# Spread names for blank records, and staging that waits for the last token rows

## What was changed

`prepare` writes a name into each of the 54 blank records of a partition: record j of partition p gets row 56j + p of `h_tab` (`FILL_STEP` is (3200 - 128) // 54 = 56) in place of row 0, by one more iota on POOL, and three waits for the count of blank instructions rise by one. In `experts_top1` VectorE waits, before it stages the first part, until the last token tile (24, slot 0) has landed.

```diff
@@ prepare
         FILL = BLOCKS // 8
+        FILL_STEP = (NPAD - P) // FILL
         blank_c = t("blank_c", [P, FILL, REC_C], F32)
...
-            sp.wait_ge(s_blank, 6)
+            sp.wait_ge(s_blank, 7)
...
             pool.memset(blank_c[:, :, 1:2], -1.0).then_inc(s_blank, 1)
+            pool.iota(blank_c[:, :, 0:1].bitcast(I32), pattern=[[FILL_STEP, FILL], [0, 1]], base=0,
+                      channel_multiplier=1).then_inc(s_blank, 1)
             pool.memset(recs[:, :, :, 3:4], 0.0).then_inc(s_blank, 1)
...
-            pool.wait_ge(s_blank, 7)
+            pool.wait_ge(s_blank, 8)
...
-                    act.wait_ge(s_blank, 7)
+                    act.wait_ge(s_blank, 8)
@@ experts_top1, VectorE
             dve.wait_ge(s_one, 2)
+            last = NT - 1
+            dve.wait_ge(s_sent[last % U], 16 * (last // U + 1))
```

## The computation

```python
x = x + _L0_gnn_ref(_layernorm(x), src, dst, edge_weight, ...)   # agg = segment_sum(w * h[dst], src), h = x @ weight_l
x = x + _L0_ffn_ref(_layernorm(x)[None], ...)[0]                 # top-1 of 8 experts, capacity 489, 256 -> 1024 -> 256, relu
x = x + _L1_gnn_ref(_layernorm(x), edge_index, edge_attr_16, ...)  # attention over the edges and self loops, 4 heads of 64
x = x + _L1_ffn_ref(_layernorm(x)[None], ...)[0]                 # top-2 of 8 experts, 256 -> 512 -> 256, gelu
```

## Where the time went without the edit

| | us |
|---|---|
| median of 3 runs | 3043.75 |
| lowest and highest run | 3033.27, 3071.56 |
| profiled execution, span from first to last instruction | 2812.5 |
| median less span (what lies around the span) | 231.25 |

### Its profile

How to read it: one execution, slowest core, us unless ns; L and a number is a source line. 1 busy time by engine, 2 the same in 40 slices (tenths; PEclk the granted TensorE clock), 3 DMA queues, 4 the chain that set the end, 5 groups by cost and what they waited for, 6 DMA issues and landing times. The chain is left out here.

```text
span 2812.5 us, 59679 instructions
## 1 busy us (share of the span) xinstructions
PE 2399.4 (85%) x16218; PEld 1927.5 (69%) x16218; DVE 1882.8 (67%) x7037; ACT 1412.3 (50%) x4548; POOL 1267.2 (45%) x1290
## 2 busy tenths in 40 slices
PE   5895869998873699956999999999999999268994
PEld 3785537886641365634999999999999998146663
DVE  8585799999866343254667666666666666865545
ACT  1583004444421122234888888888888886611110
POOL 1245777777762873033544444444444441004441
PEclk9686589999996799988999999999999998568997
DMA  5503333444461454133322222222233243152124
GB/s 175 148 29 91 99 97 100 103 104 102 105 88 61 140 174 150 58 92 119 84 73 70 74 71 72 73 71 72 72 73 72 71 73 104 58 211 68 64 61 156
DMA packets 257279, 265.66 MB, mean 94 GB/s; under 512 B 143364, under 2 KB 207743, under 8 KB 256580
## 3 DMA queue, kind: packets, MB, share of 16 engines
q0 software_dynamic: 57008, 150.20, 20.0%
q1 hardware_dynamic: 196644, 108.40, 13.9%
q10 hardware_dynamic: 3312, 3.28, 0.3%
HBM read 198.47 MB, written 63.28 MB: 93 GB/s over the span
## 5 line engine op out<-in xcount | busy, mean ns | idle before, releaser
L2214 POOL DMA_INDIRECT l_rows<-xl_tab,l_ra x454 | 443.4, 977 | 570.8 <-DMA l_ra<-rec_a 479.5
L2355 DVE CUSTOM_DVE_ANT_0 l_junk<-l_ps_lb,l_pen 128x256 bf16<-128x256 f32 x908 | 331.3, 421 | 281.7 <-PE l_ps_lb L2317 281.5
L1017 POOL DMA_INDIRECT room_a<-h_tab,c_rec x432 | 440.4, 1019 | 137.0 <-issue 79.9
L1064 PE MATMUL c_ps<-room_a 128*128 128x256 f32 x864 | 310.6, 449 | 94.2 <-DVE room_a L1346 51.6
L1064 PEld LDWEIGHTS c_ps<-room_a 128*128 128x128 f32 x864 | 161.3, 211 | 193.7 <-DVE room_a L1346 126.2
L1034 ACT ACTIVATE s_cum<-iota_f,c_row_f 128x128 f32<-128x128 f32 x391 | 122.8, 389 | 313.5 <-PE c_ps_s L1102 208.0
L2287 PE MATMUL l_ps_ag<-l_val,l_hot 128*128 128x260 f32 x908 | 256.5, 405 | 0.5 <-issue 0.5
L2252 ACT ACTIVATE l_val<-l_rows,l_val 128x64 f32<-128x64 f32 x908 | 241.7, 337 | 7.4
L2242 ACT ACTIVATE room_a<-room_a,l_cexp x908 | 241.2, 345 | 0.9 <-issue 0.8
L2277 PE MATMUL l_bank_l<-g_att_d,l_rz 128*128 128x4 f32 x1816 | 240.4, 253 | 0.3 <-ACT l_rz L2264 0.3
L2317 PE MATMUL l_ps_lb<-ident,l_ls 128*128 128x128 f32 x1816 | 235.2, 273 | 0.0
(11 more groups left out here) (574 smaller groups left out, 5607.3 us busy)
## 6 DMA issues: line engine op xcount, KB each, us to landing
m_w<-in_L_ffn_w SPq DMA_DIRECT2D x16, 1024.0 KB, 7.3
rec_a<-room_a SPq DMA_DIRECT2D x114, 102.0 KB
l_ra<-rec_a SPq DMA_DIRECT2D x227, 51.0 KB, 2.1
e_w<-in_L_ffn_W SPq DMA_DIRECT2D x16, 512.0 KB, 11.9
l_rows<-xl_tab,l_ra POOLq DMA_INDIRECT x454
room_a<-h_tab,c_rec POOLq DMA_INDIRECT x432, 2.8
xrr_tab<-q_xrr SPq DMA_DIRECT2D x25, 256.0 KB, 2.0
f_xrr<-xrr_tab SPq DMA_DIRECT2D x5, 1280.0 KB, 13.2
```

What stands on the lines that cost most here:

```text
L1017: pool.indirect_dma_start(rows[:, u, :], None, K["h_tab"], bass.IndirectOffsetOnAxis(ap=rec[:, n % RSLOTS, k, 0:1].bitcast(I32), axis=0)). ...
L1064: pe.matmul(ps[s % NB][:, :], hot[:, u, :], rows[:, s % RU, :], start=True, stop=True).then_inc(s_agg, 1)
L2214: pool.indirect_dma_start(rows[:, u, j, :], None, K["xl_tab"], bass.IndirectOffsetOnAxis(ap=ra[:, u, j, A_SRC:A_SRC + 1].bitcast(I32), axi ...
L2355: dve.tensor_tensor_reduce(junk[:, h, :], ps_lb[:, h, :], pen[:, v3, :], 1.0, -3.0e38, ALU.add, ALU.max, tmax[:, v3, h:h + 1]).then_inc(S[ ...
```

## Expected

Gathers queued on the DMA engines were taken to bound the convolution's end, and staging to hinder the token sends. -10.9 + 4.7 = -6.2 us made the span 2806.3; with some 231 us around it, 3037.5 us, range 3015 to 3058.

## Measured

The edit saved 0.6% of the run time.

| | kernel before | changed kernel |
|---|---|---|
| median of 19 runs each, us | 3043.75 | 3028.27 |
| lowest and highest, us | 3033.27, 3071.56 | 3006.58, 3048.23 |
| profiled execution: span, mean granted clock | 2812.5, 0.899 | 3034.8, 0.874 |

The ratio of the times is 0.994, 95% interval [0.992, 0.996]: some 18 us less, where 6 were forecast. To that extent it is luck that the time lies inside the range.

What follows compares the result with a forecast made beforehand.

Steps and rivals of the forecast that it cites:

- until the tail the convolution goes at POOL's pace: Convolution: POOL issues one gather each 1.25 us and sets the speed; only the end hangs on queued gathers.
- some 231 us lie around it up to the median 3043.75, and the change does not touch them: Base of the sum: time outside the 2812.5 us profiled span, added unchanged to reach the forecast time.
- Edit 1, -10.9 us: Convolution's end: spread blank names land the last gather 10.4 us earlier, plus 0.5 from the clock.
- the hot row: Convolution's tail: 22 blank blocks' gathers all read row 0, taking 1.72 us each and filling the DMA engines.
- rival (b): Convolution's end: spread rows still meet at one memory place, leaving only +4.7 us, 3048.5 us; chance 0.15.
- cover: Convolution's end: the next stage was taken to wait on the last gather's landing, so slow gathers were not hidden.
- Edit 2, +4.7 us: Experts: VectorE's wait frees the sends, but the gain goes into waits at experts 3 and 5; net slower.
- The lead: Before expert 0: five sends unhindered by staging let TensorE start 9.1 us earlier.
- the lateness of the chain: Experts: scatter, staging and cleaning all run 0.2 + 4.5 = 4.7 us later behind the wait.
- both come before 1090.7, so only the gate counts: Expert 5: TensorE arrives before its rows under either clock estimate, so their load, 4.7 us later, decides.
- rival (a): Experts: the lead is kept because stores are not late or SP does not wait; -20.0 us, 3023.8; chance 0.15.
- the clash: Experts: part 1's staging beside part 0's scatters slows three of them, 4.5 us more.

Runs made afterwards that it cites:

- r1: The kernel before, unchanged, timed and profiled again beside itself: 3028.70 us, ratio 1.0006.
- r12: r10 with POOL's wait after every eighth scatter, not fourth, plus one after every twelfth convolution gather: 2991.12 us, ratio 0.9834 to the kernel before.
- r2: The changed kernel without VectorE's new wait, so spread names alone: 3026.51 us, ratio 1.0005 to the kernel before.
- r4: The changed kernel, unchanged, run again: 3004.24 us, ratio 0.9937 to the kernel before.
- r3: The kernel before with only VectorE's wait for the last token tile added: 3005.08 us, ratio 0.9932 to the kernel before.
- r8: The kernel before without the gathers of its 22 blank blocks: ratio 0.9979 to the kernel before.
- r5: The kernel before, with POOL starting record scatters only once ScalarE has copied expert 0's transposed rows: ratio 1.0008 to the kernel before.
- r10: r9 with POOL waiting after every fourth record scatter until these have landed: 2975.38 us, ratio 0.9838 to the kernel before.
- r9: The changed kernel with staging and cleaning alternating more evenly on VectorE and attention's weights loaded at expert 7: 2997.82 us, ratio 0.9915 to the kernel before.
- r7: The changed kernel with 6 of the 105 record scatters, one per staged part; only the expert stage is meaningful: 245.9 us.

## Looking back

### Why the prediction was right in its time and wrong in its steps

**What bounds the kernel.** That "until the tail the convolution goes at POOL's pace" is nearly true of the execution in the earlier trace rows, where the gathers wait 52.1 us in all for TensorE to free a slot, and less of r1's, where they wait 83.0 us for that and 25.2 us more with no releaser named. What slows TensorE there is not shown; ScalarE's "remote" idle time (155.7 us in r12) stands beside it. The step that failed first is the base: "some 231 us lie around it up to the median 3043.75, and the change does not touch them". 1.7 us lie around the spans of all other profiles; the rest lies inside the stages. The hint stood in the table of before: a span 221 us under the lowest of its runs, with no row that explained it.

**Edit 1, -10.9 us.** The price of the hot row held (0.89 to 1.04 of DMA share at 77 to 80 GB/s in r1) and so did the cure (0.31 in r2); rival (b), that the names don't spread, is out. The Trainium skill, DMA: Bandwidth & Descriptors, section "Latency and other measured facts", reports lost bandwidth at a row pitch of 2 MiB and hardly any at 512 KiB. The 0.31 at a step of 56 KiB agrees with it. The term failed on its cover: the gathers run up to 24 slots ahead, and 18.7 to 21.0 us of other work follow the last one with either names. Measured: +1.5, [-4, +7] us for r2.

**Edit 2, +4.7 us.** The lead (9.1, measured 9.2) and the lateness of the chain (4.7, measured 4.7) were right; that three scatters would be slow was right too, at 3.7 us in place of 4.5. The Trainium skill, SBUF — State Buffer, section "SBUF: two separate sides", has VectorE and GpSimd lock each other out of a shared port pair for a whole instruction. Read as a loss of all four wide operations this gave 6.8; the trace says 4.7, with three scatters through in that time. What failed is "both come before 1090.7, so only the gate counts": TensorE comes to the gates later than in the earlier trace rows, by ScalarE's lag (r1's expert stage is 49 us longer than that of the first profile). It finds expert 5's rows there, and expert 3's too (after) or 2.5 to 3.2 us late (r4, r3) in place of 12. So the half of rival (a) that concerns the lead holds in the main, for a reason that the forecast had not seen.

**The rest, some 9 us.** The expert stage of three profiles with the wait takes 301.9, 290.5 and 292.8 us, of three without it 304.2, 304.0 and 302.9 (after, r3, r4, and r1, r2, r8): 8.6 less in the mean, though single profiles nearly meet (301.9 and 302.9); with the 9.2 that makes 17.8. More than the lead is real, because the interval of r3 begins at 13 us. ScalarE's idle time ended by "remote" in the stage is 42 to 64 us in the first three and 51 to 76 in the others, so in the mean it goes with less of the lag (54 against 67); why is not settled. r5 shows that the later start of the scatters is not the reason. r5 lacks the clash of part 0's scatters with the staging of part 1, which the changed kernel has; r10 and r12 show that pauses among the scatters take the lag away. That the clash, priced as a loss by the forecast, acts as such a pause fits all of this and was not tested by itself.

### What to carry to other kernels

Before a profile's waits are costed, compare its span with the timed runs; where they differ by 8%, ask for another profile, because a wait of a few us at a gate can be gone in an execution that is 220 us longer. A transfer that was slow and visible on the DMA engines still cost nothing here, because its consumer was some twenty blocks behind; look at what follows the last landing. And long trains of indirect DMAs on POOL can slow an engine that shares nothing with them in the program: a wait for landing after every fourth or eighth took 18 to 36 us out of a stage of 284 (r10 and r12 against r9).

### What the hardware showed that was not expected

While POOL issues indirect DMAs 1.27 us apart, ScalarE idles 17.03 and 18.42 us in r1 ahead of tiles that are ready. The two tiles at 1159.33 and before were done by 1163.41, and ScalarE took them at 1176.50 and 1195.40, the second 32 us after it was ready. The one other thing that ScalarE waits for there, the cleaning of expert 0's output, was done before 1113.37, when SP stored it:

```profile
1158.87 0.60 ACT L1553 ACTIVATE m_shared<-m_ps_x 128x512 f32<-128x512 f32 x1 [2.23 <-remote]
...
1159.33 3.50 PE L1638 MATMUL m_ps_y<-m_w,m_shared 128*128 128x256 f32 x15
1163.03 0.38 PE L1638 MATMUL m_ps_y<-m_w,m_shared 128*128 128x256 f32 x1 [0.20 <-issue]
...
1176.50 0.47 ACT L1567 ACTIVATE m_shared<-m_ps_y,m_xin 128x256 f32<-128x256 f32 x1 [17.03 <-remote]
1195.40 0.84 ACT L1567 ACTIVATE m_shared<-m_ps_y,m_xin 128x256 f32<-128x256 f32 x2 [18.42 <-remote]
```

In the expert stage the lag is absent with 6 scatters (r7), with pauses (r10 to r12), and in one profiled execution of a kernel with the full train, that of the earlier trace rows, whose scatters go at the same pace as r1's. What in the chip carries it stays open: no row names a releaser.
